# Output, key and value tiles made in fours by pairs of 64-row products

## What was changed

The last four output tiles, the eight k tiles and the eight v tiles are made in groups of four. A group has four slots of 24 matmuls. Each matmul takes 64 rows: one on the upper half of the array, one on the lower half, into two banks. Slot 0 starts banks 0 and 1, slot 1 starts banks 2 and 3, slot 2 adds the other rows to banks 1 and 0, slot 3 to banks 3 and 2. So the tiles of a group come ready two at the end of slot 2, and two at the end of slot 3. Means, variances, rows of the scale, the transposed maximum and the contexts stand at ends of slots, and some steps of VectorE change places.

```diff
+            def row_slot(quad, slot, banks, stationary, moving, signal, before=None):
+
+                pairs = ((0, 1), (2, 3), (1, 0), (3, 2))
+                if slot > 1:
+                    pe.wait_ge(rows_swap, 2 * quad + slot - 1)
+                steps = [(c, a, m) for c in range(CH) for a, m in SPLITS]
+                for at, (c, a, m) in enumerate(steps):
+                    if before and at % len(SPLITS) == 0:
+                        before(c)
+                    for h, i in enumerate(pairs[slot]):
+                        rows = slice(HD * h, HD * (h + 1))
+                        mm = pe.matmul(banks[i], stationary(i, a, c)[rows], moving(i, m, c)[rows],
+                                       start=(slot < 2 and at == 0), stop=(slot > 1 and at == len(steps) - 1))
+                if slot > 1:
+                    mm.then_inc(signal, 2)
+                else:
+                    mm.then_inc(rows_swap, 1)
+
+            def banks_of(kind, first, slot):
+                if slot < 2:
+                    for i in (2 * slot, 2 * slot + 1):
+                        main_bank((kind, first + i))
+                return [main_ps[MAIN_BANK[kind, first + i]] for i in range(4)]
...
+                row_slot(0, slot, banks, lambda i, a, c: wp[:, a, c, i * P:(i + 1) * P], lambda i, m, c: a_sb[:, m, c, cols(1)], made["H"],
...
+                row_slot({"K": 1, "V": 3}[kind] + group, slot, banks, tokens, lambda i, m, c: wkv[:, m, c, at:at + C], made[kind])
...
-            for j in range(4, 8):
-                projection(j, WHOLE)
-                if j == 5:
+            for slot in range(4):
+                projections(slot)
+                if slot == 1:
                     mean(0)
-            for n in range(SC):
-                tokens_product("K", n, FIRST)
-                if n == 2:
-                    variance(0)
-                elif n == 4:
-                    variance(1)
-                tokens_product("K", n, SECOND)
-                if n == 0:
-                    mean(1)
-                elif n == 4:
-                    rstd_to_rows(0)
-                elif n == 7:
-                    rstd_to_rows(1)
...
+            for group in range(2):
+                for slot in range(4):
+                    token_products("K", group, slot)
+                    if (group, slot) == (0, 1):
+                        mean(1)
+                    elif (group, slot) == (0, 2):
+                        variance(0)
+                    elif (group, slot) == (1, 1):
+                        variance(1)
+                        rstd_to_rows(0)
+            for group in range(2):
+                for slot in range(4):
+                    token_products("V", group, slot)
+                    if (group, slot) == (0, 0):
+                        rstd_to_rows(1)
+                    elif (group, slot) == (0, 1):
...
+                    elif (group, slot) == (1, 2):
+                        for n in range(4):
+                            context(n)
             ffn_matrix(0)
+            for n in range(4, SC):
+                context(n)
             ffn_matrix(1)
...
             keys(1)
             rstd_diagonal(0)
             keys(2)
+            keys(3)
             add_eps(1)
-            keys(3)
             keys(4)
+            keys(5)
             rstd_diagonal(1)
-            keys(5)
             keys(6)
             keys(7)
...
+            vals(0)
+            vals(1)
             dve.wait_ge(k_max_ready, 1)
             dve.wait_ge(rows_ready, 2)
             identity_times(k_max[:, :], 2).then_inc(k_diag_ready, 1)
-            vals(0)
-            vals(1)
             vals(2)
-            shift_keys(0)
-            shift_keys(1)
             vals(3)
-            shift_keys(2)
-            shift_keys(3)
+            for n in range(4):
+                shift_keys(n)
```

More of the change, by code:

```diff
@@ L331, in program @@
         vec_hi, vec_lo, ones_made = sem("vec_hi"), sem("vec_lo"), sem("ones_made")
+        rows_swap = sem("rows_swap")
         wl_averaged, wq_averaged = sem("wl_averaged"), sem("wq_averaged")
@@ L717, in ffn_out, with projections, token_products, tokens @@
                                       lambda m, c: t2_split[:, m, c, cols(half)][:, part]).then_inc(made["Y"], 1)
+            def row_slot(quad, slot, banks, stationary, moving, signal, before=None):
[19 more added lines that the diff above has]
+                return [main_ps[MAIN_BANK[kind, first + i]] for i in range(4)]
+            def projections(slot):
+                banks = banks_of("H", 4, slot)
+                row_slot(0, slot, banks, lambda i, a, c: wp[:, a, c, i * P:(i + 1) * P], lambda i, m, c: a_sb[:, m, c, cols(1)], made["H"],
+                         lambda c: pe.wait_ge(a_done, 2 * c + 2) if c < CH - 1 else pe.wait_ge(a_last, 2))
+            def token_products(kind, group, slot):
+                banks = banks_of(kind, 4 * group, slot)
+                pe.wait_ge(t_lo, CH * (group + 1))
+                pe.wait_ge(wkv_split, CH)
+                at = 0 if kind == "K" else C
+                def tokens(i, a, c):
+                    n = 4 * group + i
+                    return t_split[:, a, c, n * P:(n + 1) * P]
+                row_slot({"K": 1, "V": 3}[kind] + group, slot, banks, tokens, lambda i, m, c: wkv[:, m, c, at:at + C], made[kind])
             early = range(CH - 1)
@@ new lines, in _ @@
+            for group in range(2):
[4 more added lines that the diff above has]
+                    elif (group, slot) == (0, 1):
+                        pe.wait_ge(max_taken, SC - 1)
+                        for d in range(CH):
+                            mm = pe.transpose(kmax_ps[:, d * P:(d + 1) * P], k_max_run[:, d * P:(d + 1) * P], cst[:, IDENT, :])
+                        mm.then_inc(max_turned, 1)
+                    elif (group, slot) == (1, 0):
+                        pe.wait_ge(k_diag_ready, 1)
+                        rows_of_diagonal(kmax_ps).then_inc(k_max_rows, 1)
+                    elif (group, slot) == (1, 2):
+                        for n in range(4):
+                            context(n)
```

## The program it belongs to

```python
# layer 0, the end of it
a = jnp.einsum('bts,bcs->bct', weight, v)
h = jnp.einsum('oc,bcl->bol', w_proj, a) + b_proj[None, :, None]
return (xf + h).reshape(B, C, Hs, Ws)
...
# layer 1, on tokens t
t = t + _L1_attn_ref(_ln_t(t), W_qkv, b_qkv, W_out, b_out)
t = t + _L1_ffn_ref(_ln_t(t), qidx, scales, W)
...
# in _L1_attn_ref
q, k, v = jnp.split(x @ W_qkv.T + b_qkv, 3, axis=-1)      # then to heads
k = jax.nn.softmax(k, axis=-2)
context = jnp.einsum('bhtd,bhtv->bhdv', k, v)
out = jnp.einsum('bhtd,bhdv->bhtv', q, context)
```

## The kernel as it stood

| what | value |
|---|---|
| time before, median of 3 | 359.71 us (359.51 to 392.09) |
| time of the profiled execution | 359.56 us |
| span of its slowest core | 357.7 us |
| spans of the eight cores | 356.4 to 357.7 us |
| TensorE matmul busy | 342.0 us (96%) |
| VectorE busy | 267.0 us (75%) |
| ScalarE busy | 176.4 us (49%) |
| GpSimd busy | 169.9 us (48%) |
| TensorE on the chain that ended last | 70% of the span |
| granted TensorE clock | 1.00 in all cores |

### One profiled run, no edit

One profiled execution on the slowest core, in us unless ns is written; L12 is line 12 of the kernel. 1 busy time (PEld: TensorE's weight loads), 2 busy tenths in 40 slices (PEclk: granted clock), 3 DMA queues, 4 the chain that ended last, 5 costly groups with the idle time before them and its releaser, 6 DMA issues.

```text
span 357.7 us, 5244 instructions; the slowest of 8 cores (356.4 to 357.7 us)
## 1 busy us (share of the span) xinstructions
PE 342.0 (96%) x1778; PEld 231.2 (65%) x1778; DVE 267.0 (75%) x409; ACT 176.4 (49%) x423; POOL 169.9 (48%) x296
## 2 busy tenths in 40 slices
PE   1999999999999999999999999999999999999996
PEld 1776666575455555555444467788887778878775
DVE  3777756667788777788787599959994375489886
ACT  1577555533786668766767934603181332114200
POOL 0024244665776667676554414967750500057450
PEclk9999999999999999999999999999999999999999
DMA  7857000000006000000730015000003000000033
GB/s 191 255 201 238 1 2 0 1 2 0 0 3 229 8 0 1 3 0 0 222 73 3 1 57 179 2 0 0 2 0 119 0 3 0 2 0 0 2 117 117
DMA packets 5209, 18.18 MB, mean 51 GB/s; under 512 B 960, under 2 KB 1472, under 8 KB 4288
## 3 DMA queue, kind: packets, MB, share of 16 engines
q1 hardware_dynamic: 5184, 17.86, 15.6%
HBM read 15.76 MB, written 2.10 MB: 50 GB/s over the span
## 4 chain that ended last, share of the span: by engine, by line
PE 70%; DVE 8%; issue 6%; POOL 6%; ACT 6%; DMA 3%; SPq 1%; DVEq 0%; POOLq 0%; ACTq 0%
PE fill L413 17%; PE pv_ps L413 13%; PE scores L470 12%; PE scores L413 11%; PE fill L483 8%; PE pv_ps L483 6%; POOL total L1582 4%; DMA raw_qk<-in_w_qk 3%; DVE neg_max L1026 2%; ACT probs L871 2%; DVE centred_t L1211 1%; PE pv_ps L645 1%; ACT xn L832 1%; DVE scaled L1382 1%; ACT centred_t L914 1%
## 5 line engine op out<-in xcount | busy, mean ns | idle before, releaser
L871 ACT ACTIVATE probs<-scores,neg_max 128x512 f32<-128x512 f32 x128 | 86.3, 688 | 55.1 <-DVE neg_max L1026 54.9
L1026 DVE TENSOR_REDUCE neg_max<-scores 128x2 f32<-128x1024 f32 x64 | 76.4, 1216 | 25.7 <-PE scores L470 25.7
L470 PE MATMUL scores<-qq,kk 64*128 64x512 f32 x384 | 54.2, 410 | 1.2 <-ACT probs L871 1.1
L470 PEld LDWEIGHTS scores<-qq,kk 64*128 64x128 f32 x384 | 33.3, 184 | 27.0 <-issue 13.2
L413 PE MATMUL pv_ps<-xn,wqk 128*128 128x512 f32 x120 | 31.4, 397 | 0.0
L483 PE MATMUL pv_ps<-probs,vs 128*64 128x512 f32 x128 | 30.1, 601 | 0.8 <-POOL vs L1515 0.6
L483 PE MATMUL fill<-probs,vs 128*64 128x512 f32 x128 | 29.8, 600 | 0.1
L1489 POOL TENSOR_TENSOR max_shift<-joint_max,neg_max 128x4 f32<-128x4 f32 x32 | 10.4, 323 | 37.7 <-DVE joint_max L1033 37.6
L413 PEld LDWEIGHTS pv_ps<-xn,wqk 128*128 128x128 f32 x120 | 22.1, 188 | 7.4 <-issue 3.0
L1582 POOL TENSOR_TENSOR total<-tok 128x512 f32<-128x512 f32 x4 | 6.9, 1714 | 41.4 <-DVE tok L1387 28.7
L871 ACT ACTIVATION_READ_ACCUMULATOR probs<-scores,neg_max 128x1 f32 x128 | 26.1, 204 | 0.0
(11 more groups left out here) (194 smaller groups left out, 645.0 us busy)
## 6 DMA issues: line engine op xcount, KB each, us to landing
x_in<-in_x SPq DMA_DIRECT2D x4, 512.0 KB, 7.5
raw_qk<-in_w_qk SPq DMA_DIRECT2D x4, 512.0 KB, 16.8
wkv_raw<-in_w_kv SPq DMA_DIRECT2D x1, 2048.0 KB, 9.5
x_res<-in_x SPq DMA_DIRECT2D x4, 512.0 KB, 6.5
out<-tok SPq DMA_DIRECT2D x7, 256.0 KB, 2.1
raw_v<-in_w_v SPq DMA_DIRECT2D x1, 1024.0 KB, 12.9
raw_p<-in_w_proj SPq DMA_DIRECT2D x1, 1024.0 KB, 7.0
nf_q<-in_qidx SPq DMA_DIRECT2D x1, 1024.0 KB, 9.3
```

Of the source, the lines that this page charges most:

```text
L470: mm = pe.matmul(s_ps[half][:, cols(h)], kk[rows, pair % 2, a, s * P:(s + 1) * P], qq[rows, pair % 2, m, cols(half)], start=(n == 0), stop ...
L871: nc.scalar.activation(probs[at][:, h, cols(half)], s_ps[half][:, cols(h)], ACT.Exp, bias=neg_max[:, at, half, h:h + 1], accum_out=row_sum ...
L1026: nc.vector.tensor_reduce(neg_max[:, k % DEEP, half, :], s_ps[half][:, :].rearrange("p (h n) -> p h n", h=2), AX_X, ALU.max, negate=True). ...
```

## Forecast, written ahead of the run

The prediction took TensorE to bound the changed stretch. To 359.7 us it added 1.5 us for the pitch of the pairs and 2 us for the bank handover, giving 363.2 us; it predicted 363 us, range 357.5 to 367.

## Measured

Run time went up by 4.8%.

The changed kernel took 376.99 us, median of 4 runs (376.68 to 377.69), against 359.69 us before: ratio 1.0481, 95% interval 1.0462 to 1.0500. It is 17.3 us slower. Ratios are of fast runs alone: now and then an execution is slower with the cores of one die at a lower clock, as one of the kernel before (392.09 us) and one of a later experiment (370.54 us).

The account below looks back on a forecast made before the run.

Parts of the forecast that it names:

- TensorE bounds this part, and no work is removed: From the last output tiles to the end of the v tiles TensorE is hardly ever idle; 240 products become pairs.
- The 64-row form adds 0 to 3 us, 1.5 us likely, as a slower pitch of the pairs: Output, k and v tiles: a pair takes 0.227 to 0.24 us against 0.227 us; 240 pairs add +1.5 us.
- Pairs at 0.213 us, the way to a faster kernel: Unbroken runs of 24 pairs reach 512-column streaming time at 2.4 GHz: 3.4 us gained, waits absorbed, 356.3 us.
- The handover of banks adds 2 us net: Two tiles end together, banks wanted 2.7 us later, VectorE busy: some 4 us of new waits, net +2 us.
- 1 us in front of the first k slot: K slot 0 waits about 1 us, as VectorE runs 2.48 us of centring after output tile 4, before tile 5.
- 1 to 2 us in front of the second slot of the second four: Second four of k: VectorE has two 0.74 us evictions, the 1.23 us diagonal and running maxima between; 1 to 2 us wait.
- the variance 1 us later: The later mean pushes the variance back by about 1 us.
- set half of the new waits against old ones: Of some 4 us of new waits at the bank handover, about 2 us replace ones the old order had.

## Review

### Why the prediction was wrong

The main cause of the measured outcome is that the new order makes TensorE wait for VectorE, and that the clock halves behind the waits. The tiles of a group of four come ready two at a time, and their banks are wanted again one slot (24 products of 64 rows, 2.7 to 3.0 us) later. The variance, and with it the scale that VectorE needs for the k tiles, comes 3.7 us later than before, and VectorE has a diagonal of the scale ahead of two of the evictions. From output tile 4 to the end of the v tiles the new kernel takes 87.3 us instead of 70.8 us, 16.5 us more. TensorE idles 8.7 us in it where it idled 0.2 us, and two slots behind the idle times run mostly at 1.2 GHz and lose 4.0 us: 12.5 of the 16.5 us. With the two diagonals moved behind the evictions, and the second rows of the scale one slot later, the kernel took 368.8 us instead of 377.0 us. With the tiles made in twos, each pair finished before the next, and the small products and VectorE ordered as before, it took 369.3 us. Either gives back about half of the loss.

What the prediction said, step by step:

- **TensorE bounds this part, and no work is removed.** VectorE's busy time did stay the same (266.3 us after, 267.0 us before). But TensorE no longer bounds the part where it waits 8.7 us for VectorE.
- **The 64-row form adds 0 to 3 us, 1.5 us likely, as a slower pitch of the pairs.** The size held: with 128-row products in the same slots the kernel took 2.0 us less, and with the diagonals late, where the clock stayed full, about 2.5 us less. The reason did not. The steady pitch of a pair is that of one 128-row product, 2.72 us for 12 pairs in the v slots (277.16 to 279.88 us), 0.227 us each. A part of the cost sits where the form changes: from the start of the first mean to the second slot behind it, it is 3.62 us with 128-row products and 3.92 us with 64-row ones. The Trainium skill, "TensorEngine Tiling (Array Packing)", section Tiling Modes, says that a change of tiling mode drains TensorE; the trace agrees in that the first product behind the mean starts 1.06 us after it instead of 0.45 us, though half of this comes back within the slot. Pairs at 0.213 us, the way to a faster kernel, are seen nowhere. With the tiles made in twos the form cost more, 4.7 us: 1.0258 times the kernel before with 64-row products, 1.0126 times with 128-row ones.
- **The handover of banks adds 2 us net.** This is the step that failed: the waits grew by 8.5 us. It named the right places for the k tiles: 1 us in front of the first k slot (measured 1.23 us), and 1 to 2 us in front of the second slot of the second four (measured 3.37 us). It left out 1.25 us of a four-column cast that precedes the diagonal. It put the variance 1 us later; its products came 3.7 us later. It had no term for the v side, where the second diagonal comes behind two late evictions and takes 4.8 us with its cast instead of 2.7 us: 2.42 and 1.66 us. And it set half of the new waits against old ones, while the trace before had 0.2 us of them in the whole stretch.
- **Nothing on the clock.** A sum of durations at the full clock has no place for it. With products put into the idle times the kernel took 372.3 us, 4.7 us less, and the clock stayed full.

How much the late variance costs by itself is open: no run moved the means and variances alone. K tiles 0 and 1 lay ready for about 2.4 us before VectorE could begin, so an estimate is that up to 2.4 us of the wait of 3.37 us are due to it.

The waits of 8.5 us, the clock's 4.0 us and the form's 2 us leave 2 us of the stretch. It is no matter of the form or the clock: with 128-row products, late diagonals and the clock at 1.00, the stretch was 6.4 us longer than before, and 4.1 us of that were waits. The traces place at least a part of it beside the waits: three more slots load their first weights late, by 0.34, 0.34 and 0.30 us for VectorE, without idle time between products, and with such a late load behind it a slot runs 2.97 us from start to start (239.34 to 242.31 us) instead of 2.72 us. No run singled that out.

### What to carry to other kernels

When tiles are made to end together, follow the engine that empties them through every step it has between two evictions, and set the last eviction against the moment when the bank is wanted again; total busy time (71% of the span here) does not show this. Put an eviction that a bank waits for ahead of work that nobody waits for yet. Before small products are moved to later places, follow what hangs on them: here the scale, and with it every eviction of a k or v tile. Price idle time of TensorE twice if it runs to a few microseconds, as here (3.37 us, and 2.42 and 1.66 us close together): once as the wait, and once for the work behind it at half clock.

### What the runs showed of the hardware

- Idle time inside a busy kernel halved the clock: after 3.37 us of idle it was 0.50 from about 250 to 253 us, though TensorE was busy again from 248.74 us. It fell again, at about 266.8 us, after a wait of 2.42 us and 0.7 us of work, early in the next wait of 1.66 us, and stayed low until 273.7 us. With the diagonals moved behind the evictions, where no wait was over 1.23 us and they stood apart, it stayed at 1.00; with the tiles in twos it did so with a wait of 1.56 us.
- A pair of 64-row products side by side had the same steady pitch as one 128-row product, 0.227 us.
- A cast of 128x4 elements on VectorE took 1.25 us (243.88 to 245.13 us) while GpSimd added chunks until 242.12 + 2.98 = 245.10 us. With the diagonal moved behind the evictions, when that sum was over, the same cast took 0.17 us (246.91 us in that kernel). The Trainium skill, "SBUF — State Buffer", section "SBUF: two separate sides", tells of a port pair that VectorE and GpSimd hold in turn for a whole instruction; the two durations agree with that, and the kernel before has the same 1.25 us.
